# Tokens, selective scan and experts in one kernel: another order of the drain, B and C in eight copies in HBM, the short k-tiles of two chunks in two row tiles

## The chip, the cores and the metric

One core of one Trainium2 chip runs the whole kernel in one launch. The metric is the device time in microseconds of that core, lower is better; the time of a kernel is the median of its runs.

## The reference

One transformer-like block over 128 images of 3 x 224 x 224, all in float32. Patches of 28 x 28 x 3 = 2352 values become tokens of width 128 (64 per image and a class token), and then

```python
# tokens: patches (128, 64, 2352) @ W.T + b, class token ahead, times pos_embed -> h (128, 65, 128)
h = h + attn(layernorm(h))      # a Mamba-like mixer
h = h + ffn(layernorm(h))       # a top-1 mixture of 6 experts

# attn: xy @ in_proj.T, halves v and hs (64 channels each), depthwise conv of 3 taps and SiLU on both;
# hs_proj gives dt (8), B (8), C (8); delta = softplus(dt @ dt_proj.T + 2 b)
def step(x, inp):                       # over the 65 tokens, 8 states per channel
    dA_i, dBu_i, C_i = inp              # exp(delta A), delta B u, C
    x = dA_i * x + dBu_i
    return x, jnp.einsum('bdn,bn->bd', x, C_i)
# y = ys + u * D ; out = concat(v, y) @ out_proj.T

# ffn: softmax gates, each token goes to its best expert (128 -> 512 -> 128, exact gelu),
# its output is weighted by gate1 / (gate1 + gate2 + eps) and added to h
```

No expert ever overflows (its capacity is the whole sequence), so every token is computed by one expert.

## The kernel before

**Chunks.** The 128 images go in G = 16 chunks of 8 images (512 patch columns). A chunk's contraction of 2352 rows is 19 k-tiles on TensorE (PE): 18 full ones of 128 rows (L392), held three to a slot in a ring of 6 slots in SBUF, and a short one of KR = 48 rows (L400, ring_rem and wt_rem), which comes last and stops the accumulation. Chunks alternate between the PSUM banks psT[0] and psT[1]. SP's queue issues all x loads: load_slot(c + 1, s) as soon as slot s of chunk c has been used, one load_rem per chunk. s_ring_used counts 7 per chunk: six slots and the short tile.

**The pipeline behind a chunk.** While chunk c is multiplied, PE does front(c - 1) at k-tile 2 (centre, in_proj), variance(c - 1) at 5, out_proj(c - 3) at 7, project(c - 1) at 13 (dt, B, C) and rows(c - 3) at 14. VectorE (DVE) does, in this order: evacuate(c - 1) (L820, PSUM to hb, releases s_h), outputs(c - 3) = times_c and state_sum (L834, L840, L844), normalise, conv, residual(c - 3), inputs(c - 2) (L829), scan(c - 2) (L886, 128 x 2080), softplus(c - 1), stats(c - 3). ScalarE (ACT) does squares, logs, exponentials, SiLU and the copies out of PSUM; its decay(k) makes dA.

**B and C.** project(k) leaves 32 rows of 260 (16 of B and C for each half of the images) in PSUM, ACT copies them to bcs (L648). SP stores bcs to the HBM scratch bcd (store_bc, 32.5 KB) and, once that has landed, spreads it: two DMAs (L315) each read 16 rows of 260 (16,640 B) and write them to each of 64 partitions of bcr, so 2 x 1040 KB per chunk. In SP's queue the store stands behind slot 2's load, the spread behind slot 3's, and slots 4 and 5 behind the spread.

**Routing in three batches.** The tokens are 65 row tiles of 128, in batches of 32, 20 and 13. For each batch: route_mask (DVE), ranks (PE), route_ranks, route_gate, route_slots (DVE; L1011 releases s_slots), then GpSimd (POOL) scatters each row tile to its expert's place in HBM (L1176), and route_list (DVE, releases s_route) writes which blocks and experts the steps take. Batch 0 is routed during chunks 11 to 13 (rows of the trace from 260 us on). batch_there(b) on SP waits for s_route and for the scatters; for the last batch it also issues six DMAs of padding rows (L325) and waits for them.

**Expert steps.** 38 steps (NXT) of 256 rows: 0 to 10 need batch 0, 11 to 20 batch 1, 21 to 37 batch 2 (BASE = 0, 11, 21). A step runs through four engines: load_rows(a) (SP, L333), norm_rows(a) (DVE, L1067), transposes (PE, L512), ACT copy (L697), four up matmuls (L521), gelu (L703), four down matmuls (L533), ACT copy (L710), transposes (L544), gated(a) (DVE, L1079), store(a) (POOL, two indirect DMAs, L1184). PE's expert_step(a) takes the stages of four steps: transposes of a, up of a - 1, down of a - 2, last transposes of a - 3. load_weights(a) (SP) waits for s_up and s_dn of step a - 3: its second half waits for the down matmuls of step a - 3, which PE does in its step a - 1.

**The drain.** After the last chunk each engine's order is written out by hand: what is left of the scan pipeline (chunks 13 to 15), the routing of batches 1 and 2, the class rows and the expert steps are interleaved. On DVE, expert_step(a) is gated(a) and then norm_rows(a + 6). On SP the loads go in order of a: load_rows(a + 1), load_weights(a), and batch_there(b) stands just ahead of load_rows of the batch's first step, ahead of the weights of the step before it.

## Time and profile before

| | us |
|---|---|
| median of 3 runs | 610.53 |
| lowest and highest run | 610.46, 614.75 |
| the profiled execution's own time | 614.59 |
| its span, first to last instruction | 612.7 |
| PE busy | 543.9 (89%) |
| DVE busy | 389.6 (64%) |
| ACT busy | 253.3 (41%) |
| POOL busy | 159.2 (26%) |
| HBM read, written | 138.55 MB, 11.10 MB |
| mean granted clock of TensorE | 0.947 |

The times are those of one profiled execution; its span is 612.7 us of the 614.59 that this execution took, the rest lies around the first and the last instruction. A busy share is a mean over two stages that differ: the token stage up to about 381 us and the drain after it. Matmuls are pipelined and their ends are modelled, so a busy PE says only that it had work in flight. A 32-bit matmul shows as two instructions. The DMA share is the mean busy share of the core's 16 DMA engines.

### The profile page before, as it was taken

To read this page: it belongs to the slowest core of one execution; us is meant where nothing else is said; L and a number is where in the kernel's file an instruction comes from. 1 tells how busy PE (TensorE), PEld (TensorE's weight loads), DVE (VectorE), ACT (ScalarE), POOL (GpSimd) and SP (SyncE) were. 2 spreads that over 40 slices of the span, in tenths; PEclk is the share of its full clock that TensorE was granted. 3 is DMA by queue.
4 is the path that set the end of the run, shared out by engine and by line. 5 is a ranking of instruction groups with operands and counts; after the bars stand their busy time and mean duration, and the time that the engine had idled before them with its cause. 6 is when DMAs were issued, how large, how long until landed. Compare 5 with 4: busy or idle time off the path is not lost.

```text
span 612.7 us, 7179 instructions
## 1 busy us (share of the span) xinstructions
PE 543.9 (89%) x1961; PEld 305.9 (50%) x1961; DVE 389.6 (64%) x833; ACT 253.3 (41%) x495; POOL 159.2 (26%) x145
## 2 busy tenths in 40 slices
PE   6999989999999999999988999569949794999990
PEld 2443334434434434444433443248838683888880
DVE  1123877978978988999989888896943450222210
ACT  0144535535534534544444355544415442344440
POOL 0000000000000000000058870018873257555453
PEclk9999999999999999999999999659969798799996
DMA  8969999999999999999999996985544365677730
GB/s 334 391 215 212 331 285 273 353 275 271 351 269 292 336 254 310 347 248 309 334 246 344 318 294 200 248 176 159 163 123 135 106 193 141 209 207 200 198 106 0
DMA packets 47271, 149.41 MB, mean 244 GB/s; under 512 B 7072, under 2 KB 20051, under 8 KB 45184
## 3 DMA queue, kind: packets, MB, share of 16 engines
q1 hardware_dynamic: 41648, 138.36, 74.8%
q0 software_dynamic: 4512, 8.87, 4.3%
q10 hardware_dynamic: 1072, 1.73, 0.9%
q8 instruction: 16, 0.26, 0.2%
q14 instruction: 23, 0.19, 0.1%
HBM read 138.55 MB, written 11.10 MB: 244 GB/s over the span
## 4 chain that ended last, share of the span: by engine, by line
PE 41%; DMA 24%; DVE 12%; POOL 7%; issue 7%; DVEq 4%; SPq 1%; ACT 1%; ACTq 1%; POOLq 0%
PE ps L392 18%; DMA ring<-x_main 15%; PE ps_up L521 6%; PE ps L533 6%; POOL expert_scratch L1176 6%; DMA bc_scratch<-bcs 5%; DVEq L768 4%; DMA par<-late 2%; DVE dB L840 2%; POOL tokens_out L1184 2%; DVE dB L834 2%; PE ps L457 1%; PE ps L479 1%; DMA expert_scratch<-hrow,slot 1%; PE ps L456 1%
## 5 line engine op out<-in xcount | busy, mean ns | idle before, releaser
L392 PE MATMUL ps<-ring,wt 128*128 128x512 f32 x576 | 273.0, 610 | 11.7 <-DMA ring<-x_main 11.7
L1176 POOL DMA_INDIRECT expert_scratch<-hrow,slot x65 | 85.0, 1308 | 385.7 <-DVE slot L1011 366.8
L392 PEld LDWEIGHTS ps<-ring,wt 128*128 128x128 f32 x576 | 103.8, 191 | 138.9 <-issue 119.2
L1184 POOL DMA_INDIRECT tokens_out<-ys,ring x76 | 74.0, 973 | 58.2 <-DVE ys L1079 40.0
L521 PE MATMUL ps_up<-wt,ring 128*128 128x256 f32 x304 | 80.3, 412 | 2.7 <-ACT wt L697 1.9
L533 PE MATMUL ps<-ring 128*128 128x256 f32 x304 | 73.8, 387 | 0.3 <-ACT wt L710 0.3
L1067 DVE TENSOR_SCALAR wt<-ring 128x128 f32<-128x128 f32 x76 | 22.9, 362 | 80.3 <-DMA ring<-expert_scratch 80.3
L886 DVE TENSOR_TENSOR_SCAN dB<-dA,dB 128x2080 f32<-128x2080 f32 x16 | 71.9, 4492 | 1.5
L663 ACT ACTIVATE dA<-delta,acol 128x256 f32<-128x256 f32 x128 | 52.8, 495 | 33.0 <-DVE delta L898 33.0
L521 PEld LDWEIGHTS ps_up<-wt,ring 128*128 128x128 f32 x304 | 60.2, 209 | 11.2 <-issue 3.4
L533 PEld LDWEIGHTS ps<-ring 128*128 128x128 f32 x304 | 59.6, 196 | 9.2 <-issue 0.6
L703 ACT ACTIVATE ring<-ps_up 128x1024 f32<-128x1024 f32 x38 | 38.9, 1024 | 55.8 <-PE ps_up L521 55.8
L829 DVE TENSOR_TENSOR dB<-du,bcr 128x2080 f32<-128x2080 f32 x16 | 37.2, 2326 | 7.0 <-DMA bcr<-bc_scratch 6.1
L1079 DVE SCALAR_TENSOR_TENSOR ys<-ps,ring 128x128 f32<-128x128 f32 x76 | 22.9, 342 | 27.9 <-PE ps L544 27.9
L840 DVE TENSOR_TENSOR dB<-dB 128x1040 f32<-128x1040 f32 (+2 forms) x48 | 37.9, 791 | 4.2 <-issue 0.5
L834 DVE TENSOR_TENSOR dB<-dB,bcr 128x2080 f32<-128x2080 f32 x16 | 37.2, 2325 | 1.5
L855 DVE TENSOR_TENSOR vh<-ps_up,rs 128x256 f32<-128x256 f32 x32 | 12.0, 417 | 32.1 <-ACT rs L629 32.1
L627 ACT ACTIVATE rs<-ps_up,epsc 128x256 f32<-128x256 f32 x16 | 7.6, 474 | 57.6 <-PE ps_up L444 57.6
L471 PE MATMUL ps<-vu,par 64*128 64x256 f32 x128 | 20.0, 436 | 11.6 <-DVE vu L844 11.6
L870 DVE SCALAR_TENSOR_TENSOR cv<-vh,par,cv 128x260 f32<-128x260 f32 x64 | 28.4, 486 | 2.4
L635 ACT ACTIVATE vu<-cv 128x520 f32<-128x520 f32 x16 | 10.2, 637 | 40.7 <-DVE cv L870 40.7
L710 ACT ACTIVATE wt<-ps 128x256 f32<-128x256 f32 x38 | 14.6, 384 | 29.3 <-PE ps L533 29.3
(165 smaller groups left out, 499.6 us busy)
## 6 DMA issues: line engine op xcount, KB each, us to landing
ring<-x_main SPq DMA_DIRECT2D x96, 768.0 KB, 12.9
bcr<-bc_scratch SPq DMA_DIRECT2D x32, 1040.0 KB, 11.0
ring<-w SPq DMA_DIRECT2D x76, 256.0 KB, 3.1
ring<-expert_scratch SPq DMA_DIRECT2D x38, 138.0 KB, 2.8
ring_rem<-x_rem SPq DMA_DIRECT2D x16, 96.0 KB, 15.9
tokens_out<-ys,ring POOLq DMA_INDIRECT x76, 3.0
wt<-w_main ACTq DMA_DIRECT2D x6, 192.0 KB, 9.2
expert_scratch<-hrow,slot POOLq DMA_INDIRECT x65, 3.7
```

What stands on the lines that cost most here:

```text
L392: m = pe.matmul(psT[c % 2][:, :], wt[:, t, :], ring[:, t // SK, (t % SK) * CW:(t % SK + 1) * CW], start=(t == 0), stop=False)
L521: m = pe.matmul(ps_up[:, c * XR:c * XR + XR], w1e[:, b % NW, c * 128:c * 128 + 128], xe[:, b % 2, :], start=True, stop=True)
L533: m = pe.matmul(psDn[:, 0:XR], w2e[:, b % NW, c * 128:c * 128 + 128], hid[:, b % 2, c, :], start=(c == 0), stop=(c == 3))
L663: i = nc.scalar.activation(by_image(by_state(dA[:, k % 2, :])[:, n, :], L)[:, :, 1:L], by_image(delta[:, :], L)[:, :, 1:L], ACT.Exp, scale ...
L703: nc.scalar.activation(hid[:, b % 2, :, :], ps_up[:, :].rearrange("p (c f) -> p c f", c=4), ACT.Gelu).then_inc(s_hid, 1)
L829: nc.vector.tensor_tensor(by_state(dB[:, :]), du[:, :].rearrange("p (o f) -> p o f", o=1).broadcast_to([128, NS, FW]), by_state(bcr[:, k % ...
L834: nc.vector.tensor_tensor(dB[:, :], dB[:, :], bcr[:, k % 2, NS * FW:2 * NS * FW], ALU.mult).then_inc(s_hc, 1)
L840: nc.vector.tensor_tensor(dB[:, 0:w * FW], dB[:, 0:w * FW], dB[:, w * FW:2 * w * FW], ALU.add)
L870: i = nc.vector.scalar_tensor_tensor(out=dst, in0=src, scalar=w[:, tap:tap + 1], in1=dst, op0=ALU.mult, op1=ALU.add)
L886: nc.vector.tensor_tensor_scan(dB[:, :], dA[:, k % 2, :], dB[:, :], 0.0, ALU.mult, ALU.add).then_inc(s_scan, 1)
L1176: nc.gpsimd.indirect_dma_start(out=xsd, out_offset=bass.IndirectOffsetOnAxis(ap=slot[:, t:t + 1], axis=0), in_=hrow[:, t, :], in_offset=No ...
L1184: nc.gpsimd.indirect_dma_start(out=out.rearrange("b l d -> (b l) d"), out_offset=bass.IndirectOffsetOnAxis(ap=x[:, O_TK:O_TK + 1].bitcast( ...
```

## The change

Three things change together.

1. **B and C in eight copies.** bcd gets a dimension of NR = 8 copies. store_bc writes bcs to each of them in one DMA (its source is broadcast over the copies; destination and source are walked partition, copy, 260 elements). spread_bc reads copy r for partitions 8r to 8r + 7 of each half: its source is 8 copies x 8 repeats x one row of 16,640 B where it was 64 repeats of one row. s_bcr becomes a pair of semaphores.
2. **Short k-tiles in pairs.** ring_rem and wt_rem get 128 partitions; the short tile of an even chunk lies at partitions 0 to 47, that of the following odd chunk at 64 to 111, with the weights at both places. In an even chunk c, after its 18 full k-tiles, PE multiplies both: the even chunk's (which stops its accumulation in psT[0]) and the odd chunk's (which starts its accumulation in psT[1]). For that it waits for s_h >= c, the evacuation of chunk c - 1. The odd chunk then has 18 k-tiles only, and its last full one stops the accumulation and adds 2 to s_ring_used. SP issues two x_rem loads ahead of each even chunk, w_rem is loaded twice.
3. **The drain.** On DVE, expert_step(a) becomes norm_rows(a + 4) and then gated(a); routing of batch 1 up to its slots comes ahead of scan(14); times_c, state_sum, inputs, scan of chunks 14 and 15 move to earlier steps, route_list(1) from step 3 to behind step 4, routing of batch 2 by about one step earlier. PE and ACT follow (out_proj, rows and the class rows one step earlier, ranks(2) behind step 12, ACT's table loads and route_rstd(2) ahead of step 12). On SP, all weights of a batch's steps are loaded ahead of batch_there of the next, the first three rows of a batch follow it at once, and load_rows(a + 3) goes with load_weights(a).

```diff
@@ -48,6 +48,8 @@
+NR = 8
 EPS = 1e-5
@@ -81,9 +83,10 @@
         ring = sb("ring", [128, SLOTS, SK * CW])
-        ring_rem = sb("ring_rem", [KR, 2, CW])
+        ring_rem = sb("ring_rem", [128, 2, CW])
         wt = sb("wt", [128, KT - 1, D])
-        wt_rem = sb("wt_rem", [KR, D])
+        wt_rem = sb("wt_rem", [128, D])
         cst = sb("cst", [128, C_N])
@@ -162,7 +165,7 @@
         xsd = nc.dram_tensor("expert_scratch", [(E * RB + 1) * XR, RW], F32).ap()
-        bcd = nc.dram_tensor("bc_scratch", [2, 32, FW], F32).ap()
+        bcd = nc.dram_tensor("bc_scratch", [2, NR, 32, FW], F32).ap()
@@ -197,7 +200,8 @@
         s_const_a = sem("s_const_a")
-        s_wt = [sem(f"s_wt{i}") for i in range(SLOTS + 1)]
+        s_wt = [sem(f"s_wt{i}") for i in range(SLOTS)]
+        s_wrem = sem("s_wrem")
         s_slot = [sem(f"s_slot{i}") for i in range(SLOTS)]
@@ -229,7 +233,7 @@
         s_bcw = sem("s_bcw")
-        s_bcr = sem("s_bcr")
+        s_bcr = [sem(f"s_bcr{i}") for i in range(2)]
         s_zo = sem("s_zo")
@@ -290,9 +294,10 @@
             def load_rem(c):
-                if c >= 2:
-                    sp.wait_ge(s_ring_used, (SLOTS + 1) * (c - 1))
-                sp.dma_start(ring_rem[:, c % 2, :], x_rem[c]).then_inc(s_rem[c % 2], 16)
+                p, r = c // 2, CH * (c % 2)
+                if p >= 2:
+                    sp.wait_ge(s_ring_used, (SLOTS + 1) * (2 * (p - 2) + 1))
+                sp.dma_start(ring_rem[r:r + KR, p % 2, :], x_rem[c]).then_inc(s_rem[p % 2], 16)
@@ -302,8 +307,9 @@
                 if k >= 2:
-                    sp.wait_ge(s_bcr, 32 * (k - 1))
-                sp.dma_start(bcd[k % 2], bcs[:, :]).then_inc(s_bcw, 16)
+                    sp.wait_ge(s_bcr[k % 2], 32 * (k // 2))
+                sp.dma_start(bcd[k % 2].rearrange("r p f -> p r f"),
+                             bcs[:, :].rearrange("p (o f) -> p o f", o=1).broadcast_to([32, NR, FW])).then_inc(s_bcw, 16)
@@ -311,9 +317,9 @@
                 for half in range(2):
-                    src = bcd[k % 2, 16 * half:16 * half + 16, :].rearrange("(o j) f -> o (j f)", o=1)
+                    src = bcd[k % 2, :, 16 * half:16 * half + 16, :].rearrange("r (o j) f -> r o (j f)", o=1)
                     sp.dma_start(bcr[CH * half:CH * half + CH, k % 2, :],
-                                 src.broadcast_to([CH, 2 * NS * FW])).then_inc(s_bcr, 16)
+                                 src.broadcast_to([NR, CH // NR, 2 * NS * FW])).then_inc(s_bcr[k % 2], 16)
@@ -347,9 +353,11 @@
             load_rem(0)
+            load_rem(1)
             for c in range(PERIODS):
-                if c + 1 < G:
-                    load_rem(c + 1)
+                if c % 2 == 0 and c + 2 < G:
+                    load_rem(c + 2)
+                    load_rem(c + 3)
                 for s in range(SLOTS):
@@ -369,12 +377,17 @@
-            for a in range(NW, NXT):
-                if a + 1 in BASE:
-                    batch_there(BASE.index(a + 1))
-                if NXB[0] <= a + 1 < NXT:
-                    load_rows(a + 1)
-                load_weights(a)
+            for b in range(1, LAST + 2):
+                end = BASE[b] if b <= LAST else NXT
+                for a in range(max(BASE[b - 1], NW), end):
+                    if b > 1 and a + 3 < end:
+                        load_rows(a + 3)
+                    load_weights(a)
+                if b <= LAST:
+                    batch_there(b)
+                    for a in range(BASE[b], BASE[b] + 3):
+                        load_rows(a)
@@ -387,17 +400,25 @@
                         pe.wait_ge(s_slot[t // SK], 16 * (c + 1))
-                    if t == 0 and c >= 2:
+                    if t == 0 and c >= 2 and c % 2 == 0:
                         pe.wait_ge(s_h, c - 1)
+                    last = t == KT - 2 and c % 2 == 1
                     m = pe.matmul(psT[c % 2][:, :], wt[:, t, :], ring[:, t // SK, (t % SK) * CW:(t % SK + 1) * CW],
-                                  start=(t == 0), stop=False)
+                                  start=(t == 0 and c % 2 == 0), stop=last)
                     if t % SK == SK - 1:
-                        m.then_inc(s_ring_used, 1)
-                else:
+                        m.then_inc(s_ring_used, 2 if last else 1)
+                elif c % 2 == 0:
+                    p = c // 2
                     if c == 0:
-                        pe.wait_ge(s_wt[SLOTS], 16)
-                    pe.wait_ge(s_rem[c % 2], 16 * (c // 2 + 1))
-                    pe.matmul(psT[c % 2][:, :], wt_rem[:, :], ring_rem[:, c % 2, :], start=False, stop=True).then_inc(s_ring_used, 1)
+                        pe.wait_ge(s_wrem, 32)
+                    else:
+                        pe.wait_ge(s_h, c)
+                    pe.wait_ge(s_rem[p % 2], 32 * (p // 2 + 1))
+                    for i in range(2):
+                        r = slice(CH * i, CH * i + KR)
+                        m = pe.matmul(psT[i][:, :], wt_rem[r, :], ring_rem[r, p % 2, :], start=(i == 1), stop=(i == 0))
+                    m.then_inc(s_ring_used, 1)
@@ -570,30 +591,31 @@
             ranks(1, G - 2)
-            for a in range(1, 6):
+            for a in range(1, 5):
                 expert_step(a)
             out_proj(G - 2)
-            expert_step(6)
+            expert_step(5)
             rows(G - 2)
-            for a in range(7, 10):
+            for a in range(6, 9):
                 expert_step(a)
             out_proj(G - 1)
+            expert_step(9)
+            rows(G - 1)
             expert_step(10)
-            rows(G - 1)
             class_out()
...
             class_row()
-            for a in range(12, 14):
-                expert_step(a)
+            expert_step(12)
             ranks(2, G)
-            for a in range(14, NXT + 3):
+            for a in range(13, NXT + 3):
                 expert_step(a)
...
                 act.dma_start(wt[:, SK * t:SK * t + SK, :], w_main[:, SK * t:SK * t + SK, :]).then_inc(s_wt[t], 16)
-            act.dma_start(wt_rem[:, :], w_rem).then_inc(s_wt[SLOTS], 16)
+            for r in (0, CH):
+                act.dma_start(wt_rem[r:r + KR, :], w_rem).then_inc(s_wrem, 16)
             act.dma_start(par2[:, :], late).then_inc(s_const_a, 16)
@@ -741,25 +763,25 @@
             gelu_tables()
-            for a in range(0, 6):
+            for a in range(0, 5):
                 expert_step(a)
             class_columns(G - 2)
-            expert_step(6)
+            expert_step(5)
             copy_rows(G - 2)
-            for a in range(7, 10):
+            for a in range(6, 9):
                 expert_step(a)
             class_columns(G - 1)
+            expert_step(9)
+            copy_rows(G - 1)
             expert_step(10)
-            copy_rows(G - 1)
             expert_step(11)
...
             nc.scalar.activation(hrow[:, NT - 1, 0:IW], psR[:, 0:IW], ACT.Copy).then_inc(s_hrow, 1)
-            expert_step(12)
             log_exp_tables()
...
             gelu_tables()
-            for a in range(13, NXT + 2):
+            for a in range(12, NXT + 2):
                 expert_step(a)
@@ -825,7 +847,7 @@
                 dr()
-                dve.wait_ge(s_bcr, 32 * (k + 1))
+                dve.wait_ge(s_bcr[k % 2], 32 * (k // 2 + 1))
                 nc.vector.tensor_tensor(by_state(dB[:, :]), du[:, :].rearrange("p (o f) -> p o f", o=1).broadcast_to([128, NS, FW]),
@@ -1080,11 +1102,9 @@
-            AHEAD = 6
             def expert_step(a):
+                norm_rows(a + NN)
                 gated(a)
-                norm_rows(a + AHEAD)
@@ -1125,46 +1145,44 @@
             norm_rows(1)
+            route_ranks(1)
+            route_gate(1)
+            route_slots(1)
             scan(G - 2)
             norm_rows(2)
-            route_ranks(1)
-            route_gate(1)
             norm_rows(3)
-            route_slots(1)
-            norm_rows(4)
+            times_c(G - 2)
+            state_sum(G - 2)
+            expert_step(0)
+            inputs(G - 1)
+            expert_step(1)
+            scan(G - 1)
+            residual(G - 2)
+            expert_step(2)
+            times_c(G - 1)
+            expert_step(3)
+            state_sum(G - 1)
+            expert_step(4)
             stats(G - 3)
-            times_c(G - 2)
-            norm_rows(5)
-            expert_step(0)
-            state_sum(G - 2)
-            expert_step(1)
-            inputs(G - 1)
-            expert_step(2)
-            residual(G - 2)
             route_list(1)
-            expert_step(3)
-            scan(G - 1)
-            expert_step(4)
-            times_c(G - 1)
             expert_step(5)
-            state_sum(G - 1)
             stats(G - 2)
+            residual(G - 1)
             expert_step(6)
-            residual(G - 1)
+            class_residual()
             expert_step(7)
-            class_residual()
+            stats(G - 1)
             expert_step(8)
-            stats(G - 1)
             class_stats()
+            route_mask(2)
             expert_step(9)
-            route_mask(2)
+            route_gate(2)
             expert_step(10)
-            route_gate(2)
-            expert_step(11)
             route_ranks(2)
             route_slots(2)
+            expert_step(11)
+            route_list(2)
             expert_step(12)
-            route_list(2)
             for a in range(13, NXT):
```

## Rows read from the trace of the kernel before

**Rows 1.** The page's part 4: the chain that ended last, by engine.

```profile
PE 41%; DMA 24%; DVE 12%; POOL 7%; issue 7%; DVEq 4%; SPq 1%; ACT 1%; ACTq 1%; POOLq 0%
```

**Rows 2.** Windows: PE, PEld, DVE, ACT, POOL busy, granted clock, DMA share, GB/s.

```profile
144.00:168.00 24.00, 24.00 (x75) 10.35 (x75) 20.63 (x33) 11.96 (x26) 0.00 (x0) 1.00 0.96 293
```

**Rows 3.** Timeline of PE, L400: start us, us, engine, line, op, tiles, count.

```profile
27.87 1.12 PE L400 MATMUL ps<-ring_rem,wt_rem 48*128 48x512 f32 x2
...
48.62 1.12 PE L400 MATMUL ps<-ring_rem,wt_rem 48*128 48x512 f32 x2
...
189.70 1.12 PE L400 MATMUL ps<-ring_rem,wt_rem 48*128 48x512 f32 x2
...
212.62 1.12 PE L400 MATMUL ps<-ring_rem,wt_rem 48*128 48x512 f32 x2
...
259.50 1.12 PE L400 MATMUL ps<-ring_rem,wt_rem 48*128 48x512 f32 x2
```

**Rows 4.** The chain in order of time, token stage: start us, us, what.

```profile
160.95 5.33 DMA bc_scratch<-bcs
167.53 14.68 DMA ring<-x_main
```

**Rows 5.** Timeline of DVE, evacuate of chunks 10 and 13.

```profile
260.66 0.75 DVE L820 SCALAR_TENSOR_TENSOR hb<-ps,par 128x512 f32<-128x512 f32 x1 [0.49 <-PE ps L400]
...
335.83 0.72 DVE L820 SCALAR_TENSOR_TENSOR hb<-ps,par 128x512 f32<-128x512 f32 x1
```

**Rows 6.** Timelines of DVE and POOL in the drain; brackets: idle before, and releaser.

```profile
411.10 0.18 DVE L1011 CAST slot<-gt 128x20 int32<-128x20 f32 x1
...
450.36 0.60 DVE L1067 TENSOR_SCALAR wt<-ring 128x128 f32<-128x128 f32 x2 [6.42 <-DMA ring<-expert_scratch]
...
520.27 0.60 DVE L1067 TENSOR_SCALAR wt<-ring 128x128 f32<-128x128 f32 x2 [15.12 <-DMA ring<-expert_scratch]
...
493.92 0.96 POOL L1176 DMA_INDIRECT expert_scratch<-hrow,slot  x1 [10.68 <-DVE slot L1011]
```

**Rows 7.** The chain in order of time, drain.

```profile
454.19 2.08 PE ps L471 x8
...
461.74 0.93 PE ps L479 x8
...
528.95 1.73 PE ps_up L521 x8
...
532.84 1.73 PE ps_up L521 x8
```

**Rows 8.** The DMA view of the window 144.5 to 154.5, the spread alone.

```profile
DMA packets 147, 2.14 MB, mean 214 GB/s; under 512 B 17, under 2 KB 17, under 8 KB 18
...
q1 hardware_dynamic: 146, 2.14, 100.8%
```

**Rows 9.** The DMA view of the window 156 to 166, x loads.

```profile
DMA packets 819, 3.98 MB, mean 398 GB/s; under 512 B 112, under 2 KB 144, under 8 KB 819
```

**Rows 10.** DMA view of 540 to 570: packets, MB, share of 16 engines.

```profile
q1 hardware_dynamic: 4180, 5.14, 65.2%
```

**Rows 11.** Timeline of PE: variance and the full k-tiles behind it.

```profile
197.31 0.65 PE L444 MATMUL ps_up<-sq,one_d 128*64 128x256 f32 x4
197.90 1.98 PE L392 MATMUL ps<-ring,wt 128*128 128x512 f32 x4
```

**Rows 12.** Windows of DVE: busy, granted clock, DMA share, GB/s; route_list(1), and behind ranks(2).

```profile
429.74:434.38 4.64, 3.67 (x22) 1.00 0.46 143
...
480.90:483.30 2.40, 1.94 (x12) 0.50 0.13 39
```

**Rows 13.** Timeline of PE, the transposes of expert step 3.

```profile
416.11 0.38 PE L512 MATMUL ps<-cst,wt 128*128 128x128 f32 x2
```

**Rows 14.** Timeline of SP's queue at the start of batch 2.

```profile
505.58 6.41 SPq L325 DMA_DIRECT2D expert_scratch<-pad  x6
518.02 0.40 SPq L333 DMA_DIRECT2D ring<-expert_scratch  x1
```

## Prediction

> **What bounds the kernel now.** I read the page's chain first [rows 1]: PE has 41% of it and DMA 24%, so no single engine is the bound and each stage needs its own look. There are two. In the token stage (16 chunks, up to about 381 us) the table of windows shows PE busy all 24 us of a window while the DMA engines stand at 0.96 [rows 2]: both are full. The order of PE's matmuls says which is fuller. The short k-tile (L400) ends each chunk; where PE waits for nothing, two of them lie 212.62 - 189.70 = 22.92 us apart, and in chunk 1, which has no out_proj and rows, 48.62 - 27.87 = 20.75 [rows 3]. Chunks 1 to 10 at PE's pace would take 2 x 20.75 + 8 x 22.92 = 224.9 us; they take 259.50 - 27.87 = 231.6. The 6.7 us lost belong to DMA: the nine chunks 2 to 10 average (259.50 - 48.62) / 9 = 23.43 us, and the chain there runs from the B/C store (5.33 us) to the x slot that is issued behind the spread (14.68 us) [rows 4]. From 260.66 to 335.83 VectorE takes over: three chunks with route work in them last 75.2 us from evacuate to evacuate without a wait, 25.1 each [rows 5].
>
> The drain (from 381 us) is bound by the batches of expert tiles. VectorE stands 6.42 us waiting for the first rows of batch 1 and 15.12 us for those of batch 2; GpSimd waits 10.68 us for the slots of batch 2 [rows 6]. After 520 us an expert step comes every 532.84 - 528.95 = 3.89 us and nothing can be gained there [rows 7].
>
> **The spread with eight copies.** While only the spread runs, 147 packets move 2.14 MB in 10 us, at a share of 100.8% [rows 8]. 129 of them are rows of 16,640 B (18 are under 8 KB), so one takes 160 / 129 = 1.24 us on its engine, 13.4 GB/s. x loads run at 398 GB/s over all 16 engines, 24.9 each [rows 9]. So an engine is at half speed in the spread, and there are two readings: 64 partitions reading one row of HBM get in each other's way, which copies would mend, or the 64 destination partitions are the limit, which they would not. Bounds for the spread of a chunk (128 rows): 8 rows per engine x 1.24 = 9.9 us if nothing changes, 2.13 MB / 398 = 5.4 us if it runs like x. I take 9.9: destination and size stay as they are, and the x loads that are twice as fast differ from the spread in that too. The Trainium skill ("SBUF — State Buffer", Door 1: The DMA port swizzle) says that partitions 0 to 63 reach only 8 of 16 ports, about 218 GB/s; the trace's 214 agrees, and by that rule copies in HBM bring nothing.
>
> **The store with eight copies.** 7 x 33,280 B = 0.233 MB more, in 256 packets of 1,040 B where there were 32, 16 per engine instead of 2. From below: 0.233 MB at 398 GB/s is 0.6 us. From above, the small packets of the expert stage: 4180 packets in 30 us at 65.2% of 16 engines, 0.075 us each [rows 10], x 14 = 1.06 us. I take 0.8. It lies in a loop that closes through DMA: project, B/C copy, store, spread, the slot issued behind the spread, the k-tile that waits for it. On SP's queue slots 3, 4 and 5 stand behind the store and the spread, so they are later by as much. Over chunks 2 to 10: 9 x 0.8 = 7.2 us more (5.4 to 9.5). Under VectorE's 25.1 us per chunk it is hidden (23.43 + 0.8 = 24.2).
>
> **The short k-tiles side by side.** Now each chunk has one: matmul and switch of tile size take about 1.05 us (two instructions of 512 columns; 16 of them make 16.8 us). Afterwards each pair of chunks has one block of four such instructions in two row tiles. Nearest row: the four instructions of variance, in two column tiles, 256 columns each, last 197.90 - 197.31 = 0.59 us with their switch [rows 11]; with 512 columns about 1.2 to 1.3. So 2.10 becomes 1.3, 0.8 saved in a pair; if the tiles ran one after another 0.2, fully together 1.05. It counts only where PE is the bound: under the forecast chunks 1 and 15, 1.6 us. The extra wait for s_h in an even chunk is for an evacuate done at the start of that chunk, so it costs nothing; behind it on PE only the next chunk's matmuls queue. Loading two x_rem at once moves the same bytes. The second copy of w_rem is 24 KB, hidden before the first use at 27.87.
>
> Main stage: +7.2 - 1.6 = +5.6 us.
>
> **The new order of the drain.** I walked it with the durations of the trace, from the last token matmul (381.4). Slots of batch 1 lose their norm_rows and don't stand behind the scan: ready at 406.9 instead of 411.28 [rows 6]. GpSimd's 20 scatters begin 4.4 us sooner, and their end is no longer what batch 1 waits for: now route_list(1), 4.64 us long [rows 12] and moved behind step 4, is done only at about 448.3, and SP is in load_weights(10) until step 9's down matmul, about 452.6. It must not cost: norm_rows(11) is due only at 459, and steps 5 to 10 have rows. norm_rows(2) however comes after the scan (4.49), so PE's steps 2 and 3 start about 3 us later. In return state_sum(15) no longer stands behind norm_rows(11): ready about 441, and out_proj(15) starts at 446 instead of 454.19 [rows 7]. From step 3 (416.11 before [rows 13], 419.2 now) PE sets the pace: 17 steps to step 19 x 3.89 = 66.1; between them two out_proj (1.1 each), two rows (0.93), class_out, class_row and ranks, about 6.3 together [rows 7]; and gaps I find in the walk: rows(14) 0.8, step 8 0.4, step 9 behind route_list(1) 2.2, step 11 1.0, ranks(2) 1.7, step 16 behind route_list(2) 0.8, 6.9 together. 419.2 + 66.1 + 6.3 + 6.9 = 498.5. Slots of batch 2 are ready at about 477 instead of 493.9 [rows 6], so their scatters (24.1 us from the first issue at 493.92 to 518.02) have landed by 502 to 505 and stop being the bound.
>
> What is late next is SP: it now loads weights(20) first, which wait for step 19's down matmul (498.5), and only then issues six pads. They took 505.58 to 518.02 with the landing and the scatter's [rows 14]; alone about 11.3. So rows(21) are issued at 498.5 + 1.1 + 11.3 = 510.9 instead of 518.02, 7.1 sooner, and since norm_rows now stands ahead of gated, step 21's transposes start about 1 us closer behind them. Drain: -8.1 us. Bounds: -5 if TensorE's clock falls to its lower level (granted 0.50, 1.2 GHz) after the gap before ranks(2), as it is after the gap that stands there now [rows 12], -11 if half the gaps don't occur. Zero is a rival below.
>
> Sum against the profiled execution's own span: 612.7 + 5.6 - 8.1 = 610.2. That execution took 614.6 us and the three runs 610.46 to 614.75; I apply the difference of -2.5 to their median, 610.53: 608.0 us.
>
> **Rivals.**
> - The spread gets fast (5.4 us). For it: halves of 64 rows that all read one place, at half speed. Against: 64 destination partitions, as said. Then PE is the bound: 6.7 us of waits go, five odd chunks and chunk 15 give 6 x 0.8 = 4.8, the drain 8.1: 610.5 - 19.6 = 591.
> - The spread goes over fewer engines (the other side, slower). The source's outermost dimension becomes 8 copies where it was 64 rows. If 8 engines carry 16 rows each at today's 1.24 us, the spread takes 19.8 us, and x behind it 4.72 MB / 398 = 11.9: with the store 32.5 us a chunk. Nine chunks x 9.1 + five x (32.5 - 25.1) - 8.1 = 111 us more: 721. If each of the 8 engines doubles its speed (to that of x), it takes 10.7 and nearly nothing changes. It decides as soon as the spread grows by 1 us a chunk. Nothing in the trace shows such a source. The Trainium skill ("DMA: Bandwidth & Descriptors", Rules for kernel authors) says that an outermost dimension of size c below 16 confines a DMA to at most c engines; by it one of these two sub-cases must come.
> - The drain's order gains nothing: the gaps before step 9 and ranks(2) widen and SP's pads begin where they did. 610.5 + 5.6 = 616.
>
> **How the numbers follow.** Forecast 0.55, its own range 600 to 614 (store 5.4 to 9.5, drain -5 to -11, pair 0.2 to 1.05). Fast spread 0.17 (588 to 593). Fewer engines 0.13. Drain without gain 0.15. The range 588 to 618 leaves out the third and a little of the fourth. A change under 1% (6.1 us) is about what the measurement cannot tell from none. Faster by over 1%: 0.17 + 0.16 of the forecast's low end = 0.33; slower: 0.13 + 0.09 = 0.22; within: 0.45.
>
> **What would show it.** The spread: packets of 16,640 B again at 1.24 us and landing in about 11 us; if 5 to 6, the first rival, if 20, the second. The store: chunks 2 to 10 at 24.2 us between short k-tiles. The pair: one block of four L400 instructions of about 1.3 us in even chunks, none in odd ones. Drain: state_sum(15) 60 us after the last token matmul, slots of batch 2 after 96, rows(21) after 129.5, with the pads the last releaser and VectorE still waiting about 10 us. The forecast is wrong if packets of the spread change their duration either way, or if step 21 starts elsewhere.

## The result, and the profile after

The changed kernel takes 814.7 us (813.8 to 816.8, four runs) where the kernel before took 611.0 on the same chip: ratio 1.332, 95% interval 1.326 to 1.338. It is a third slower. The profiled execution took 814.4 us with a span of 812.0, 199.3 more than the 612.7 of before.

The page of the kernel after, its parts 1, 2, 4, 5 and 6:

```profile
PE 565.9 (70%) x1961; PEld 312.0 (38%) x1961; DVE 390.7 (48%) x833; ACT 254.1 (31%) x495; POOL 156.4 (19%) x145
...
DMA packets 50663, 153.16 MB, mean 189 GB/s; under 512 B 6832, under 2 KB 23443, under 8 KB 48576
...
DMA 58%; PE 31%; DVE 2%; issue 2%; SPq 2%; ACT 1%; ACTq 1%; DVEq 1%; POOL 0%; POOLq 0%
...
L406 PE MATMUL ps<-ring,wt 128*128 128x512 f32 x576 | 294.8, 650 | 176.8 <-DMA ring<-x_main 170.6
...
L851 DVE TENSOR_TENSOR dB<-du,bcr 128x2080 f32<-128x2080 f32 x16 | 37.2, 2326 | 186.0 <-DMA bcr<-bc_scratch 186.0
...
ring<-x_main SPq DMA_DIRECT2D x96, 768.0 KB, 24.6
```

The chain, PE 41% and DMA 24% before [rows 1], is now DMA 58%. No work was added to the engines (L406 has the same 576 matmul instructions as L392 had), they stand still: TensorE 176.8 us ahead of L406, VectorE 186.0 us ahead of the multiply that takes the spread B. An x slot needs 24.6 us from issue to landing, where it was 12.9. The DMA engines move nearly the same bytes as before (153 MB and 149), only at 189 GB/s in place of 244.

The short k-tiles count the chunks, now once for two of them. Timeline of PE, L420:

```profile
32.74 1.13 PE L420 MATMUL ps<-ring_rem,wt_rem 48*128 48x512 f32 x4
91.11 1.13 PE L420 MATMUL ps<-ring_rem,wt_rem 48*128 48x512 f32 x4
...
463.92 1.13 PE L420 MATMUL ps<-ring_rem,wt_rem 48*128 48x512 f32 x4
```

From 91.11 to 463.92 lie ten chunks, 37.3 us each; chunks 2 to 10 took 23.4 before [rows 3]. The chain shows one turn of the loop, in the order of [rows 4]:

```profile
198.60 3.53 DMA bc_scratch<-bcs
...
202.15 0.61 SPq L321
...
203.42 26.65 DMA ring<-x_main
...
230.11 2.07 PE ps L406 x2
232.18 1.01 PE ps L477 x2
233.19 1.18 PE ps L478 x2
...
234.79 4.02 DMA bc_scratch<-bcs
```

The store is not longer (3.53 and 4.02 us; it was 5.33). The slot behind the spread went from 14.68 to 26.65 us. And the matmuls that close the loop run at the lower of TensorE's two clock levels (granted 0.50 from 230 to 232, 1.2 GHz), after TensorE has stood still. The table of windows, columns as in [rows 2]; the DMA view of 219 to 227; and VectorE's wait in the same turn:

```profile
203.00:219.00 16.00, 15.85 (x50) 6.43 (x48) 10.65 (x23) 7.33 (x14) 0.00 (x0) 1.00 0.95 186
219.00:227.00 8.00, 0.00 (x0) 0.00 (x0) 0.00 (x0) 0.00 (x0) 0.00 (x0) 0.82 0.98 144
227.00:240.00 13.00, 9.89 (x26) 4.54 (x28) 9.84 (x14) 4.15 (x11) 0.00 (x0) 0.72 0.70 251
...
230.00:232.00 2.00, 1.89 (x2) 0.50 (x2) 1.91 (x2) 0.00 (x0) 0.00 (x0) 0.50 0.52 212
```
```profile
DMA packets 154, 1.15 MB, mean 144 GB/s; under 512 B 21, under 2 KB 21, under 8 KB 122
```
```profile
228.33 2.33 DVE L851 TENSOR_TENSOR dB<-du,bcr 128x2080 f32<-128x2080 f32 x1 [11.77 <-DMA bcr<-bc_scratch]
```

From 219 to 227 no compute engine is busy while the DMA engines are 98% busy and move 144 GB/s. In the loop the spread was issued at 202.15 and VectorE got it at 228.33. Afterwards two matmul instructions of 512 columns need 2.07 us where two needed 1.0 to 1.1 at full clock. From 230 to 232, behind the spread, the DMA engines move 212 GB/s at a share of 0.52: half of them are busy, and each of those has about the rate of an x load (212 / (16 x 0.52) = 25.5 GB/s).

Of the 199.3 us, 192.4 had come by the end of the last token matmul (573.8, before 381.4); the drain took 238.2 us where it took 231.3. Its start is late for the same reason, the last two spreads. Timeline of DVE, and one row of PE:

```profile
595.97 2.33 DVE L851 TENSOR_TENSOR dB<-du,bcr 128x2080 f32<-128x2080 f32 x1 [11.73 <-DMA bcr<-bc_scratch]
...
629.27 2.32 DVE L851 TENSOR_TENSOR dB<-du,bcr 128x2080 f32<-128x2080 f32 x1 [3.36 <-DMA bcr<-bc_scratch]
```
```profile
604.26 0.69 PE L533 MATMUL ps<-cst,wt 128*128 128x128 f32 x2 [15.63 <-DVE wt L1089]
```

### The profile page after: what moved, and what is told of

It is laid out like the page before. It is cut to its first block, busy times and chain, and to the rows that moved or that the text cites. A ratio compares the mean times of both kernels' runs of the same rounds, so it can differ in the third digit from the quotient of the medians.

```text
span 812.0 us, 7180 instructions
## 1 busy us (share of the span) xinstructions
PE 565.9 (70%) x1961; PEld 312.0 (38%) x1961; DVE 390.7 (48%) x833; ACT 254.1 (31%) x495; POOL 156.4 (19%) x145
## 4 chain that ended last, share of the span: by engine, by line
DMA 58%; PE 31%; DVE 2%; issue 2%; SPq 2%; ACT 1%; ACTq 1%; DVEq 1%; POOL 0%; POOLq 0%
DMA ring<-x_main 46%; PE ps L406 10%; PE ps_up L542 7%; PE ps L554 6%; DMA bc_scratch<-bcs 4%; DMA bcr<-bc_scratch 3%; DMA ring<-w 2%; PE ps L478 2%; DMA par<-late 2%; PE ps L477 2%; SPq L321 1%; PE ps L500 1%; PE ps L533 1%; PE ps L565 1%; PE ps L420 1%
## 5 line engine op out<-in xcount | busy, mean ns | idle before, releaser
L406 PE MATMUL ps<-ring,wt 128*128 128x512 f32 x576 | 294.8, 650 | 176.8 <-DMA ring<-x_main 170.6
L406 PEld LDWEIGHTS ps<-ring,wt 128*128 128x128 f32 x576 | 110.9, 205 | 307.0 <-DMA ring<-x_main 182.2
L1194 POOL DMA_INDIRECT expert_scratch<-hrow,slot x65 | 82.2, 1265 | 580.2 <-DVE slot L1033 560.9
L851 DVE TENSOR_TENSOR dB<-du,bcr 128x2080 f32<-128x2080 f32 x16 | 37.2, 2326 | 186.0 <-DMA bcr<-bc_scratch 186.0
L670 ACT ACTIVATE bcs<-ps 32x260 f32<-32x260 f32 x16 | 6.0, 376 | 240.3 <-PE ps L478 240.3
L685 ACT ACTIVATE dA<-delta,acol 128x256 f32<-128x256 f32 x128 | 52.8, 495 | 21.3 <-DVE delta L920 21.3
L533 PE MATMUL ps<-cst,wt 128*128 128x128 f32 x76 | 16.0, 295 | 32.0 <-DVE wt L1089 32.0
L1089 DVE TENSOR_SCALAR wt<-ring 128x128 f32<-128x128 f32 x76 | 22.9, 350 | 12.3 <-DMA ring<-expert_scratch 12.2
L500 PEld LDWEIGHTS ps<-iw,h2T 128*128 128x128 f32 x128 | 19.6, 215 | 14.8 <-issue 10.5
## 6 DMA issues: line engine op xcount, KB each, us to landing
ring<-x_main SPq DMA_DIRECT2D x96, 768.0 KB, 24.6
```

What stands on the lines that cost most here:

```text
L406: m = pe.matmul(psT[c % 2][:, :], wt[:, t, :], ring[:, t // SK, (t % SK) * CW:(t % SK + 1) * CW], start=(t == 0 and c % 2 == 0), stop=last)
L685: i = nc.scalar.activation(by_image(by_state(dA[:, k % 2, :])[:, n, :], L)[:, :, 1:L], by_image(delta[:, :], L)[:, :, 1:L], ACT.Exp, scale ...
L851: nc.vector.tensor_tensor(by_state(dB[:, :]), du[:, :].rearrange("p (o f) -> p o f", o=1).broadcast_to([128, NS, FW]), by_state(bcr[:, k % ...
L1194: nc.gpsimd.indirect_dma_start(out=xsd, out_offset=bass.IndirectOffsetOnAxis(ap=slot[:, t:t + 1], axis=0), in_=hrow[:, t, :], in_offset=No ...
```

## The experiments

**What made it slow.** Theory 1: the source's outermost dimension, 8, lets 8 of the 16 engines carry a spread. Theory 2: eight places in HBM are slow. Theory 3: another part of the change. The first experiment puts the suspected form alone into the kernel before:

```diff
-  src = bcd[k % 2, 16*half:16*half+16, :].rearrange("(o j) f -> o (j f)", o=1)
-  ... src.broadcast_to([CH, 2 * NS * FW])
+  src = bcd[k % 2, 16*half:16*half+16, :].rearrange("(u o j) f -> u o (j f)", u=1, o=1)
+  ... src.broadcast_to([8, CH // 8, 2 * NS * FW])
```

> The kernel before with only the form of the spread's source changed: one copy in HBM as before, but the 64 repeats are written as 8 times 8 with step 0 in both (outermost dimension 8), as many bytes and packets, from the same addresses. The semaphore of the spreads is a pair, for even and odd chunks. Theory 1: 8 engines carry it, a chunk takes about 37.4 us, so 14 x 14 = 196 us more, about 800 us (780 to 815). Theory 2, the eight places in HBM: no change, 611 us (605 to 617).

808.1 us, ratio 1.320 (1.315 to 1.324). Its page has the signature of the kernel after:

```profile
DMA 60%; PE 29%; DVE 2%; SPq 2%; issue 2%; POOL 2%; ACT 1%; ACTq 0%; DVEq 0%; POOLq 0%
...
L395 PE MATMUL ps<-ring,wt 128*128 128x512 f32 x576 | 292.3, 643 | 170.4 <-DMA ring<-x_main 170.4
...
ring<-x_main SPq DMA_DIRECT2D x96, 768.0 KB, 24.1
```

The same bytes from the same addresses, in as many packets: how the repeat is written is worth 196 us. Then the other way round, the changed kernel without the copies:

```diff
-  bcd = ... [2, NR, 32, FW]
+  bcd = ... [2, 32, FW]
-  ... bcs[:, :]...broadcast_to([32, NR, FW])
+  ... bcs[:, :]
-  ... src.broadcast_to([NR, CH // NR, 2 * NS * FW])
+  ... src.broadcast_to([CH, 2 * NS * FW])
```

> The changed kernel with the eight copies undone: store and spread of B and C as before (32 rows stored once, a source of 64 repeats with step 0), the pairing of the short k-tiles and the new order of the drain kept. Theory 1, the source's outermost dimension of 8 holds the spread to 8 of 16 engines: without it a chunk is back at 23.4 us, and what is left of the change is 8.1 saved in the drain and 1.6 by the pair, so about 601 us (596 to 612). Theory 2, eight places in HBM are slow to read or write: the same 601. Theory 3, the pairing holds TensorE up, or the new order of SyncE's queue does: most of the 204 us stays, over 750.

606.4 us, 0.990 (0.987 to 0.994), 5.3 us less than before by the medians and not 9.7 (the forecast's 8.1 and 1.6). Theory 3 is out. Two runs change only the number of copies, `NR = 16` and `NR = 4`:

```diff
-NR = 8
+NR = 16   # and 4 in the other run
```

> The changed kernel with 16 copies in place of 8, so that the source's outermost dimension is 16 (16 x 4 rows). The store has 512 rows of 1,040 B, twice those of the changed kernel. Theory 1: all 16 engines carry the spread again, 8 packets each, and the time falls to one copy's 601 plus the longer store, (512 - 32) / 16 x 0.047 us = 1.4 us of engine time a chunk, so 601 to 621 us. Theory 2, copies in HBM are slow: still 800 us or more.

622.4 us, 1.017 (1.014 to 1.021): twice as many places in HBM, and the loss of 200 us is gone. It ends just above the range, 16 us over one copy. Its short k-tiles lie 24.4 us a chunk apart (125.21 to 271.50, six chunks) against one copy's 23.3, so the 16 copies cost 1.1 us a chunk, which I put down to the long store.

> The changed kernel with 4 copies in place of 8: the source is [4 copies, 16 with step 0, row]. Theory 1, the engines are as many as the outermost dimension: 4 engines with 32 rows each a chunk. If a row of 16,640 B keeps the 1.3 us that it took on one of 8 and on one of 16 engines, 41 us a spread; with the 13.4 us that lie between the end of a spread and the start of the next (37.4 less 24) a chunk takes 55 us, 17.4 more than with 8 copies, 14 x 17.4 = 244 more than 815: about 1,060 us. Were 1.3 us what engines get that share a common limit, a row would take 0.65 us and the time stay at 815. Theory 2, copies are slow to read: fewer copies are quicker, under 815.

1069.8 us, 1.748 (1.738 to 1.758). From the page:

```profile
DMA 70%; PE 22%; DVE 2%; issue 2%; SPq 1%; ACT 1%; ACTq 0%; DVEq 0%; POOL 0%; POOLq 0%
...
L406 PE MATMUL ps<-ring,wt 128*128 128x512 f32 x576 | 292.2, 645 | 411.3 <-DMA ring<-x_main 405.3
...
ring<-x_main SPq DMA_DIRECT2D x96, 768.0 KB, 41.0
```

The dose goes as theory 1 says: 16, 8 and 4 give 622, 815 and 1070 us. Theory 2 has the order the wrong way round. The number of engines can be read in this trace too, from 290 to 302, where little but the spread is left:

```profile
DMA packets 53, 0.76 MB, mean 63 GB/s; under 512 B 5, under 2 KB 5, under 8 KB 9
...
q1 hardware_dynamic: 53, 0.76, 25.6%
```

A share of 25.6% of 16 engines is four. Its 44 long packets have at most 12 x 16 x 0.256 = 49 engine-us, 1.1 us each where it was 1.24: a row costs its engine nearly as much with 4 engines as with 16, they hardly gain speed by being fewer.

**The store alone.** The changed kernel, with the spread reading copy 0 in 64 repeats:

```diff
-  src = bcd[k % 2, :, 16*half:16*half+16, :].rearrange("r (o j) f -> r o (j f)", o=1)
-  ... src.broadcast_to([NR, CH // NR, 2 * NS * FW])
+  src = bcd[k % 2, 0, 16*half:16*half+16, :].rearrange("(o j) f -> o (j f)", o=1)
+  ... src.broadcast_to([CH, 2 * NS * FW])
```

> The changed kernel with the store in eight copies kept and the spread reading only the first of them in 64 repeats (outermost dimension 64). It prices the store alone, against one copy's 606.4 us. The store has 224 packets of 1,040 B more, 14 an engine, at 0.047 to 0.072 us: 0.7 to 1.0 us a chunk in at most 14 chunks, 606 to 620 us; the prediction's term was 5.6 us less than 1, so 612. Was it the store that cost the 200 us, it stays at 800.

612.8 us, 6.4 over one copy (6.0 if each is set against the kernel before of its own chip).

**Drain and pair, each alone.** The first is the kernel with one copy without the pairing, with load_rem, w_rem and tok_ktile as before too, so against the kernel before only the order of SyncE, TensorE, ScalarE and VectorE in the drain is changed (and the spreads' semaphore is a pair, as in all these runs). The cuts of code are set against the changed kernel:

```diff
-  ring_rem = sb("ring_rem", [128, 2, CW])
-  wt_rem = sb("wt_rem", [128, D])
+  ring_rem = sb("ring_rem", [KR, 2, CW])
+  wt_rem = sb("wt_rem", [KR, D])
...
```

> The kernel before with only the new order of the drain (and the pair of semaphores of the spreads). The prediction's sum: 8.1 us less than before, 603 us. With drain and pair together (one copy) 5.3 us less were measured. Theory D: the drain gave nearly all of that, 604 to 608 us. Theory P: the drain gave nothing and the pair all, 610 to 612 us.

604.7 us, 0.988 (0.985 to 0.990), 7.6 us less. The four steps of the prediction's walk can be read in its trace: slots of batch 2 (DVE), the wait of VectorE behind them, and SP's queue.

```profile
476.31 0.18 DVE L1019 CAST slot<-gt 128x13 int32<-128x13 f32 x1
...
511.03 0.60 DVE L1075 TENSOR_SCALAR wt<-ring 128x128 f32<-128x128 f32 x2 [11.65 <-DMA ring<-expert_scratch]
```
```profile
498.69 0.33 SPq L345 DMA_DIRECT2D ring<-w  x1
499.80 6.44 SPq L328 DMA_DIRECT2D expert_scratch<-pad  x6
508.78 3.96 SPq L336 DMA_DIRECT2D ring<-expert_scratch  x4
```

Slots at 476.5 (forecast 477, before 493.9), the pads from 499.80 (forecast 498.5 + 1.1), rows(21) at 508.78 (forecast 510.9, before 518.02).

The second keeps the pairing and undoes the copies and the drain, on all four engines:

```diff
-  norm_rows(a + NN)
-  gated(a)
+  gated(a)
+  norm_rows(a + AHEAD)
...
```

> The kernel before with only the two short k-tiles of a pair of chunks side by side in two row tiles (weights doubled, both loads of a pair ahead of its even chunk). The prediction's sum: 0.8 us in each of chunks 1 and 15, 1.6 us less, 609 to 611 us. Theory P: the pair gave the 5.3 us, 605 to 607 us. A third: the pair costs (psum of both chunks wanted early, x_rem two chunks at once), over 612 us.

614.2 us, 1.0032 (1.0010 to 1.0053): 2.0 us more, not 1.6 less. The block does what it should: the last one starts its four instructions at 358.90 and the next k-tile starts at 359.96, 1.06 us later, so a pair costs what a single chunk cost:

```profile
358.90 1.13 PE L414 MATMUL ps<-ring_rem,wt_rem 48*128 48x512 f32 x4
359.96 1.98 PE L400 MATMUL ps<-ring,wt 128*128 128x512 f32 x4
```

One loss can be seen, ahead of the first short k-tile. PE, this kernel:

```profile
20.10 0.39 PE L422 MATMUL ps<-par,cen 128*128 128x6 f32 x2 [3.43 <-DMA par<-late]
20.35 0.31 PE L423 MATMUL ps<-cst,par 128*128 128x128 f32 x1
20.49 6.15 PE L400 MATMUL ps<-ring,wt 128*128 128x512 f32 x10
...
30.88 1.13 PE L414 MATMUL ps<-ring_rem,wt_rem 48*128 48x512 f32 x4
```

and the kernel before:

```profile
18.80 0.39 PE L407 MATMUL ps<-par,cen 128*128 128x6 f32 x2 [1.35 <-DMA par<-late]
19.04 0.31 PE L408 MATMUL ps<-cst,par 128*128 128x128 f32 x1
19.18 4.46 PE L392 MATMUL ps<-ring,wt 128*128 128x512 f32 x10
```

TensorE waits 3.43 us for `late` where it waited 1.35, and the ten matmul instructions (five k-tiles) behind the wait take 6.15 us where they took 4.46: the granted clock is 0.58 from 20.1 to 24.0, it was 1.00 there. That makes 3.0 us at the first short k-tile (30.88 against 27.87); by the last token matmul 0.5 are left (381.9 against 381.4). So the trace doesn't show where the 2.0 us of the whole lie. Two traces alone prove little here, as a wait of 3.53 us stands in a kernel without the pairing too (the spread over 128 partitions in four cuts, below). But `late` is used at 20.1 to 21.3 us in all six traces with the pairing and at 18.7 to 19.8 in all thirteen without it. Why, I argue and have not tried: two more x_rem loads (192 KB) and a second w_rem (24 KB) are in flight with it at the start.

**What halves a spread's rate.** In [rows 8] a row of 16,640 B is on its engine for 1.24 us, half the rate of x. Three suspects: 64 partitions at a time, one row read again and again, long packets. First one transfer over all partitions, source in 16 blocks (8 with the first half's rows, 8 with the other's):

```diff
-  for half in range(2):
-    ... bcr[CH*half:CH*half+CH, k % 2, :], src.broadcast_to([CH, 2 * NS * FW])
+  src = bcd[k % 2].rearrange("r (o j) f -> r o (j f)", o=1)
+  ... bcr[:, k % 2, :], src.broadcast_to([16, 8, 2 * NS * FW])
```

> The kernel before with B and C in 16 blocks in HBM (eight with the 16 rows of the first half, eight with those of the other; two stores, 256 rows), and the spread as one transfer over all 128 partitions, source [16, 8 with step 0, row]: engine e writes partitions 8e to 8e + 7, so both halves of the partitions are written at once. Theory A: the 214 GB/s of a spread over 64 partitions is a limit of what 64 partitions can take; over 128 at once the same 2.13 MB goes at up to the 398 GB/s of the slots, 5.4 us in place of 9.9. That is 4.5 us less on a loop of 23.4, less 0.8 for the longer store, in 9 to 14 chunks: 560 to 585 us. Theory B: 1.24 us is what an engine needs for a packet of 16,640 B wherever it lands: the spread stays at 9.9 us and the time is 611 plus the store's 7 us, 611 to 620 us.

619.7 us, 1.012 (1.009 to 1.016). No gain, and in the DMA view of 149 to 155 the rate is that of [rows 8]:

```profile
DMA packets 80, 1.33 MB, mean 222 GB/s; under 512 B 0, under 2 KB 0, under 8 KB 0
```

Then short packets, each spread cut by columns into four transfers, over 64 and over 128 partitions:

```diff
+  for q in range(4):
+    cut = slice(1040 * q, 1040 * q + 1040)
-    ... bcr[..., k % 2, :], src.broadcast_to([..., 4160])
+    ... bcr[..., k % 2, cut], src[..., cut].broadcast_to([..., 1040])
```

> The kernel before with each spread over 64 partitions cut into four transfers of 4,160 B a partition: 512 packets in place of 128 a chunk, same bytes, same partitions one after the other. What limits a spread to 210 GB/s is open: a packet of 16,640 B took 1.29 us (12.9 GB/s an engine), one of 6,144 B 0.238 us (25.8). Theory L, the length of a packet: 4,160 B at 25.8 GB/s are 0.16 us, 32 a chunk per engine, 5.2 us in place of 10, and the time falls by 4.8 in 9 to 14 chunks: 545 to 570 us. Theory P64, the 64 partitions: no gain; 10 us, 608 to 620 us. Theory E, what an engine does with a source it reads again and again: no gain either.

611.9 us, 1.0007 (0.998 to 1.004), and of 145 to 151:

```profile
DMA packets 383, 1.28 MB, mean 214 GB/s; under 512 B 75, under 2 KB 75, under 8 KB 383
```

Theory L falls as the only cause.

> As the run over all 128 partitions (source in 16 blocks, 619.7 us), with the one transfer cut into four of 4,160 B a partition. Theory L, the length of a packet: 5.2 us a spread in place of 10, 555 to 580 us. Theory P64 has already fallen for packets of 16,640 B; were both limits there, length and 64 partitions, this run falls and the one that is cut over 64 partitions stays. Theory E: no gain, 615 to 625 us.

608.2 us, 0.992 (0.989 to 0.995). No theory had this: 4 us less, with 269 GB/s in the middle of a spread (below), neither 214 nor 400. Then other rows, read from x_main:

```diff
-  src = bcd[k % 2, 16*half:16*half+16, :]...     # one row, broadcast_to([CH, 4160])
+  src = x_main[k]...                             # 64 rows of 4160 for each half
```

> The kernel before with the spread reading 64 different rows of 16,640 B of x_main (1.06 MB a half) in place of one row 64 times: as many packets, bytes and partitions. What B and C hold in the scan is then wrong, the rest of the work is the same. It tells whether the 1.29 us of a packet come from reading one row again and again. Theory E, they do: copies in HBM are then worth making, a packet takes 16,640 B / 25.8 GB/s = 0.65 us, a spread 5.2 us, the time 545 to 575 us. Theory W, it is the writing of a row into one partition, or the length of a packet: 10 us a spread as before, 608 to 616 us.

611.9 us, 1.001 (0.999 to 1.003). I first took this for the end of theory E. In the view of 146 to 152 the rate is still that of [rows 8]:

```profile
DMA packets 95, 1.31 MB, mean 218 GB/s; under 512 B 16, under 2 KB 16, under 8 KB 16
```

But one suspect taken away at a time shows nothing if two of them each hold the rate alone. So both at once, one transfer of 128 rows of x_main to 128 partitions (the two edits above together), then the same in four cuts, then with aligned pieces of 4,096 B:

> The kernel before with the spread as one transfer over all 128 partitions that reads 128 different rows of 16,640 B of x_main (what B and C hold in the scan is wrong, the rest of the work is the same; no eight-fold store is in it beyond that of the run with 16 blocks). Each of the three earlier runs took away one suspect alone: reading one row again and again, writing 64 partitions at a time, long packets. This one takes away the first two. If both held the spread together, a packet of 16,640 B falls from 1.29 to about 0.65 us and the time to 555 to 580 us; if it is the length after all, 10 us a spread and 612 to 622 us.

606.3 us, 0.990 (0.988 to 0.993). The time missed its range by far, the mechanism is there. DMA view of 188 to 192, inside a spread:

```profile
DMA packets 105, 1.67 MB, mean 416 GB/s; under 512 B 3, under 2 KB 3, under 8 KB 6
...
q1 hardware_dynamic: 105, 1.67, 97.1%
```

99 long packets in 4 us x 16 x 0.971 = 62 engine-us, 0.62 us each: half of 1.24. And its chain:

```profile
PE 67%; DVE 11%; DMA 5%; POOL 5%; issue 5%; DVEq 4%; ACT 1%; ACTq 1%; SPq 0%; POOLq 0%
```

DMA is out of it, 5% where it had 24%, and all that is won is 5.9 us, for PE is next. The short k-tiles of chunks 0 and 10 show it:

```profile
30.25 1.12 PE L407 MATMUL ps<-ring_rem,wt_rem 48*128 48x512 f32 x2
...
255.06 1.12 PE L407 MATMUL ps<-ring_rem,wt_rem 48*128 48x512 f32 x2
```

Chunks 1 to 10 take 224.8 us. The prediction gave 224.9 for PE's pace.

> As the last, cut into four transfers of 4,160 B a partition: takes away all three suspects, so it is nearest to the x loads (128 partitions, other rows, 6,144 B a packet at 0.238 us). If these three are all there is, 0.16 us a packet, 5.2 us a spread and 550 to 580 us. If it stays at 10 us and 606 to 614 us, something else does it: where in a partition it is written, or that 4,160 and 16,640 B are no multiples of 512.

605.7 us, 0.990 (0.977 to 1.003), and 422 GB/s from 186 to 191.

> As the last, in pieces of 4,096 B from rows 18,432 B apart (so each read begins at a multiple of 512 B) and a last piece of 256 B. If beginnings and lengths are what holds it, a packet of 4,096 B takes 0.16 us and the time is 5.2 + 0.4 us a spread, 550 to 580 us; if not, it is as the last run.

606.7 us, 0.993 (0.989 to 0.996). Length and alignment change nothing beside the run before them; with PE next, the times alone could not have shown it, but the rate is over 400 GB/s with the long rows and with the short ones. What was left was the kind of memory and the range of addresses:

```diff
-  rows = x_main[k]...[0:128*4160], 128 rows, each read once
+  rows = x_main[k]...[0:16*4160], 16 rows, broadcast_to([16, 8, 4160])                # near
+  rows = x_main[k]...[0:128*4160], every eighth row, broadcast_to([16, 8, 4160])      # far
```

> As the run over 128 partitions from 128 different rows of x_main (606.3 us, GB/s of the spread some 360), but from 16 adjoining rows of x_main, each read 8 times by step 0 (B and C in the scan are wrong again). It differs from the run with 16 blocks of bc_scratch (619.7 us, 226 GB/s) in nothing but the memory that is read. Theory R, the reading again or the small range (266 KB) halves the rate: a packet at 1.25 us, about 10 us a spread, 612 to 622 us. Theory S, it was that bc_scratch had just been written: 0.62 us a packet, 604 to 609 us.

618.8 us, 1.009 (1.003 to 1.015). DMA view of 149 to 155:

```profile
DMA packets 80, 1.33 MB, mean 222 GB/s; under 512 B 0, under 2 KB 0, under 8 KB 0
```

> As the last, with the 16 rows 133,120 B apart in x_main (the range of the 128 different rows, 2.1 MB), each read 8 times. Theory R1, reading one row again and again is what costs: as the last run, 1.25 us a packet. Theory R2, it is the small range of addresses that 16 engines read at once: 0.62 us a packet, 604 to 609 us; then copies that lie far apart could be read at full rate, though in this kernel they would have little to bring.

624.2 us, 1.016 (1.006 to 1.027), and of 151 to 157:

```profile
DMA packets 81, 1.34 MB, mean 223 GB/s; under 512 B 0, under 2 KB 0, under 8 KB 0
```

Theory R1. An engine that reads the same row eight times running has half the rate, in bc_scratch and in x_main, and with the next engine's row adjoining or 133 KB away. One thing changes along with the reading: the source is written with a third dimension of step 0, and no run has that form with different rows. Why the cut into four softens it (the view of 169 to 174 of that run) stays open:

```profile
DMA packets 367, 1.34 MB, mean 269 GB/s; under 512 B 44, under 2 KB 44, under 8 KB 367
```

**A version that beats both.** The drain's order, the k-tiles as before, and the spread over 128 partitions in four cuts (three of the diffs above in one kernel):

> The two parts that gained, together: the new order of the drain (604.7 us) and the spread over all 128 partitions from 16 blocks in HBM, cut into four transfers (608.2 us; 4.0 less than before). They lie in different stages, the last 230 us and the chunks ahead of them, so the gains add: 7.5 + 4.0 us, about 600.5 us (598 to 604). If the drain is held by DMA instead, as more transfers on SyncE's queue might make it, only the larger of the two remains, 604 to 607.

599.9 us, ratio to the kernel before 0.980 (0.977 to 0.983), 12.2 us less. The two gains add.

## Why the prediction was wrong

It said 608 us, range 588 to 618; it is 815. The mechanism stood among the rivals, with 0.13 and 721 us.

**The spread, the step that failed.** "I take 9.9: destination and size stay as they are." The sum went over destination and size and left out the one thing the diff changed in the transfer, the form of its source. The count of engines was handled as a rival that "nothing in the trace shows". The 8-fold form alone costs 196 us (808.1) and its removal brings 606.4. The rule of the Trainium skill cited there ("DMA: Bandwidth & Descriptors", Rules for kernel authors: an outermost dimension of size c under 16 holds a DMA to at most c engines) agrees with the times for 4, 8 and 16 and with the shares of 0.52 and 25.6%. A trace that doesn't show a form can't speak against a rule about that form; a chance of 0.13 for it had no ground but that silence. The sub-case that excused it, each of the 8 engines doubling its speed, would follow if the 214 GB/s into 64 partitions were a limit that the engines share. It didn't come: four engines have 63 GB/s together and still need 1.1 us a row. Reading one row again, which each of them does, holds an engine that much by itself in the runs over 128 partitions; whether it is the whole reason with four or eight engines was not separated.

**The size of that rival.** 721 against 815 (or 808 for the form alone). Of the 94 us between, 73 lie in the token stage (it had 119 more there, measured 192) and 15 in the drain. Its loop of 32.5 us was 37.3. Three terms were short:
- The spread takes longer than 16 rows x 1.24 = 19.8 us. The x slots that start meanwhile on the free engines don't run at their own rate beside it: 186 GB/s in 203 to 219 and 144 in 219 to 227, at a share of 0.95 and 0.98. The 32 long packets and 101 x packets of 219 to 227 would be 65 us of engine time at the rates of [rows 8] and [rows 9]; the engines were busy for 125. The rival had one after the other at full rate each. Which of the two kinds is slower can't be told from it.
- TensorE's clock. It stood still from 219, and the loop's own matmuls behind it went at half speed (2.07 us for two instructions where two take 1.0 to 1.1), with about as much again in the two projections. [rows 12] shows the same fall behind a gap; it was used for the drain only.
- The drain was credited with -8.1 there too. But the last two spreads run into it (11.73 and 3.36 us of VectorE's time, 15.63 of PE's), and it came out 6.9 longer.

**The store.** Forecast 0.8 us a chunk over nine chunks, 7.2. Measured 6.4 us in all (612.8 - 606.4), and between short k-tiles 0.8 us a chunk from chunk 2 to 10 (24.0 against 23.2), 0.5 from chunk 4 to 10 (23.8 against 23.3). The sum is about right; the size for one chunk depends on where one begins to count.

**The pair.** Forecast -1.6, measured +2.0 (ratio 1.0010 to 1.0053); with the drain's -7.6 it gives -5.6, near the -5.3 of the kernel with one copy. The block itself is at the good end of its bounds: 2.10 became 1.06, not 1.3, so the row tiles run fully together. The step that failed, as far as the traces show it, is "Loading two x_rem at once moves the same bytes. The second copy of w_rem is 24 KB, hidden": the same bytes over the kernel, but more of them ahead of chunk 0, where PE waits for `late`. The wait was 1.35 us before; no row of it had been read, so the cover was claimed and not looked up. That these loads delay `late` is argued, and where the 2.0 us of the whole lie stays open.

**The drain.** Forecast -8.1 (bounds -5 to -11), measured -7.6 (ratio 0.985 to 0.990). Its steps hold one by one: state_sum(15) done 60.2 us after the last token matmul (forecast 60), slots of batch 2 after 95 (96), rows(21) after 127.7 (129.5; 508.78 - 381.1), the pads the last releaser, VectorE still waiting, 11.65 us. This rests on the kernel with the drain alone; in the changed kernel it is buried.

**The fast spread.** Forecast 591 if it came. It did come in the run with 128 different rows, 606.3 with the old drain and the old k-tiles. Less the drain's 7.6 that is 599, where the forecast without the pair's 4.8 is 596: PE's pace is reached (224.8 us) and the 6.7 us of waits are gone. What the pair is worth where PE is the bound is not known; no run has it together with the fast spread. My two readings were posed as one against the other, "which copies would mend" or "which they would not". Both hold a spread at half rate: 64 destination partitions limit it alone, and so does the reading again, and eight copies mend neither, since each engine still reads its copy over and over. The page on the port swizzle (the Trainium skill, "SBUF — State Buffer", Door 1: partitions 0 to 63 reach 8 of the 16 ports) agrees with the first half: with other rows, 64 partitions stay at 218 GB/s and 128 reach 416. The second half is shown by the runs over 128 partitions, 416 GB/s against 222 and 223.

## What to carry to other kernels

Read a DMA edit by its form first: in whichever way a repeat is written, the outermost dimension must not fall below the 16 engines; 8 there made a spread more than twice as long, 4 four times. A resource that looks half used may have two limits of the same height, so take suspects away in pairs before giving one up, and ask what is next: here the whole limit, lifted, is worth 6 us. Bytes that are moved ahead in time are not free because their sum is unchanged; look up what waits in the stretch they move into.

## What the runs showed of the hardware

- With an outermost dimension of 4, 8 and 16 the program took 1070, 815 and 622 us. The DMA share was 0.26 with 4 (290 to 302) and 0.52 with 8 (230 to 232), when little else was under way. With four engines a row took 1.1 us, with sixteen 1.24: the engines left free hardly speed the others up.
- A row of 16,640 B takes an engine about 1.2 to 1.3 us if each transfer writes to 64 partitions (218 GB/s), or if the engine reads one row eight times running (222 and 223 GB/s), and 0.62 us (416 GB/s) if neither is so. Both together are no slower than one (214 GB/s).
- Cutting the rows to 4,160 B changes nothing over 64 partitions (611.9 us, 214 GB/s) and helps over 128 with reading again (269 GB/s in place of 222). Not explained.
- Four matmul instructions of 48 rows and 512 columns in two row tiles take 1.06 us to the next instruction (358.90 to 359.96), what two take in one (27.87 to 28.93, kernel before).
